# A ring of gathered rows with two turns instead of three

**Profiler page.** One profiled execution on the slowest core, in us unless ns is written; L12 is line 12 of the kernel. 1 busy time (PEld: TensorE's weight loads), 2 busy tenths in 40 slices (PEclk: granted clock), 3 DMA queues, 4 the chain that ended last, 5 costly groups with the idle time before them and its releaser, 6 DMA issues. The chain is left out here.

```text
span 5799.0 us, 92578 instructions
## 1 busy us (share of the span) xinstructions
PE 4025.3 (69%) x14064; PEld 2471.8 (43%) x14065; DVE 3488.8 (60%) x11985; ACT 1690.4 (29%) x5296; POOL 2699.2 (47%) x2292
## 2 busy tenths in 40 slices
PE   0877777789899999760774787466676664219990
PEld 0333434344477777550553444233333333206660
DVE  3665555556699999762345333577777777304443
ACT  0223333323232333210002231266666662001110
POOL 1116888854388888413012000577777771340006
PEclk9888898989899999865558998788877886559995
DMA  5336777754477777724323111344444440341114
GB/s 137 126 133 113 112 116 111 115 78 71 69 106 100 104 106 102 169 68 148 114 85 119 51 39 46 105 119 118 117 117 118 118 117 13 133 144 62 63 60 137
DMA packets 448370, 591.33 MB, mean 102 GB/s; under 512 B 68436, under 2 KB 376491, under 8 KB 447268
## 3 DMA queue, kind: packets, MB, share of 16 engines
q0 software_dynamic: 184000, 280.60, 28.0%
q1 hardware_dynamic: 236952, 285.24, 16.0%
q10 hardware_dynamic: 27360, 24.92, 1.2%
HBM read 328.75 MB, written 262.60 MB: 102 GB/s over the span
## 5 line engine op out<-in xcount | busy, mean ns | idle before, releaser
L648 POOL DMA_INDIRECT agg<-rows,idx x880 | 1437.0, 1633 | 529.5 <-ACT rows L626 265.3
L2510 POOL DMA_INDIRECT ring<-projected,ix x880 | 861.4, 979 | 850.5 <-ACT ix L2696 582.6
L2795 PE MATMUL pa<-weighted,one_hot 128*128 128x264 f32 x1760 | 711.3, 522 | 296.5 <-DVE weighted L2636 278.8
L661 PE MATMUL pr<-XN,mt 128*128 x1760 | 660.9, 465 | 26.7 <-ACT mt L632 0.7
L2795 PEld LDWEIGHTS pa<-weighted,one_hot 128*128 128x128 f32 x1760 | 348.6, 235 | 566.8 <-DVE weighted L2636 265.6
L1878 POOL DMA_INDIRECT y_in<-expert_out,expert_row x150 | 143.3, 956 | 854.6 <-PEq L1871 806.8
L626 ACT ACTIVATE rows<-pr 128x260 f32<-128x260 f32 x880 | 340.5, 387 | 564.8 <-POOLq L647 334.1
L865 PE MATMUL acc<-z,v 128*128 128x512 f32 (+1 forms) x1000 | 471.6, 581 | 29.7 <-DVE z L823 29.7
L632 ACT ACTIVATE mt<-pm 128x128 f32<-128x128 f32 x880 | 241.4, 274 | 621.5 <-PE pm L670 609.6
L2636 DVE TENSOR_TENSOR weighted<-ring,step_weight 128x264 f32<-128x264 f32 x880 | 364.7, 420 | 89.3 <-issue 81.2
L2645 DVE TENSOR_TENSOR XN<-pa,XN 128x264 f32 x880 | 376.4, 428 | 48.1 <-DVE XN L2645 32.7
(11 more groups left out here) (357 smaller groups left out, 6759.4 us busy)
## 6 DMA issues: line engine op xcount, KB each, us to landing
src_rows<-srows SPq DMA_DIRECT2D x110, 512.0 KB, 5.0
agg_in<-agg SPq DMA_DIRECT2D x40, 650.0 KB, 7.1
xi<-expert_in SPq DMA_DIRECT2D x190, 128.0 KB, 2.0
expert_out<-yo ACTq DMA_DIRECT2D x190, 128.0 KB, 1.7
expert_in<-zeros SPq DMA_DIRECT2D x47, 512.0 KB, 5.1
agg<-zeros SPq DMA_DIRECT2D x75, 260.0 KB, 2.3
agg<-rows,idx POOLq DMA_INDIRECT x880
ring<-projected,ix POOLq DMA_INDIRECT x880, 2.8
```

Of the source, the lines that this page charges most:

```text
L648: pool.indirect_dma_start(out=self.g.agg[a][:, :], out_offset=bass.IndirectOffsetOnAxis(ap=self.IDX[:, h, j:j + 1], axis=0), in_=self.R[:, ...
L661: pe.matmul(self.pr[:, j % 2, 0:GW], self.MT[:, j % 4, :], cut(self.g.XN, at * GW, [1, GW]), start=True, stop=True).then_inc(self.s_r, 1)
L2510: pool.indirect_dma_start(out=RG[:, b, j, :], out_offset=None, in_=flat(g.xp, 0, [XW, NP], [1, XW]), in_offset=bass.IndirectOffsetOnAxis(a ...
L2795: pe.matmul(pa[:, j % 4, 0:AW], OH[:, j % 4, :], PR[:, j % 4, :], start=True, stop=True).then_inc(s_pa, 1)
```

**Old kernel.**

| what | value |
|---|---|
| median of 3 runs | 5800.3 us |
| the profiled execution, its own time | 5800.81 us |
| its span in the profile | 5799.0 us |
| gathers into the ring (GpSimd), busy | 861.4 us, 880 of them |
| idle before these gathers | 850.5 us, of it 582.6 us before the first |
| one-hot matmuls `pa` (TensorE), busy | 711.3 us |
| weighing (VectorE), busy | 364.7 us |

**Reference program.**

```python
x_proj = (x @ W).reshape(n, H, D)                       # 8 heads of 32
alpha_src = jnp.einsum('nhd,hd->nh', x_proj, a_src)
e = alpha_src[row] + alpha_dst[col]
m = jax.ops.segment_max(e, col, num_segments=n)
e_exp = jnp.exp(e - m[col])
s = jax.ops.segment_sum(e_exp, col, num_segments=n)
att = e_exp / (s[col] + 1e-16)
out = jax.ops.segment_sum(att[:, :, None] * x_proj[row], col, num_segments=n)
```

**Modification.** The ring, and with it the buffers for indices, penalties, step weights and the carried state, has two turns instead of three. The turns are laid out in a loop body of two instead of three, with 27 rounds instead of 18; the last turn stays outside the loop. All else follows from the constant. `QUARTERS`, the order of the work and the number of gathers are as they were.

```diff
@@ -2409,7 +2409,7 @@
 
 QUARTERS = 4
 QB = U // QUARTERS
-RINGS = 3
+RINGS = 2
 ROUNDS = (TURNS - 1) // RINGS
 assert ROUNDS * RINGS == TURNS - 1 and ROUNDS >= 2
```

**Estimate beforehand.** The prediction took the gathers to set the pace, with a wait for the weighing of step 3 laid bare each turn: 5800 us plus 53 times 4.45 us (236 us) gives 6036 us, range 6012 to 6064 us.

**Outcome.** The kernel now needs 4.9% more time.

| | before | after |
|---|---|---|
| median time | 5803.69 us (4 runs, 5797.27 to 5809.09) | 6085.77 us (4 runs, 6085.56 to 6087.04) |
| span of the profiled execution | 5799.0 us | 6083.8 us |
| first to last start of the 880 gathers | 1128.3 us | 1406.9 us |

The ratio is 1.0487, with a 95% interval of 1.0469 to 1.0505: the ring of two turns is slower by 282 us. The stretch of the gathers alone is longer by 278.6 us, so nearly all of the loss lies in it.

A forecast was written before the change was run, and what follows sets the result against it.

The forecast's parts named there:

- the chain: Each turn: last gather, landing (2.8 us), scores, transpose, two scans, weighing of step 3, to about 4001.05 us; three turns hid it.
- the later groups of four: Gathers after a turn's first four: the second group starts at about 4006.5 us, needs step 7 (weighed from 4005.20), adds nothing.
- the consumers have slack: Engines using the gathered data keep up and wait; the scan of the next turn's scores sat idle 1.81 us.
- the restart of the gathers: GpSimd after the weighing of step 3: next gather 0.30 us later, at about 4001.35 us, 4.45 us later than before.
- the 236 us forecast: Total added wait on the path: turns 2 to 54, 53 times 4.45 us.
- gathers catch up after a pause: Gather queue: each turn wins back its 4.45 us, time stays at 5800 us; chance within 0.2% was 0.02.
- the wait for step 7: Second group's wait could bind too, by half a microsecond a turn, 6060 us; no chance of its own given.

**Why the prediction was right in its direction and too low in its size.**

The forecast was 6036 us, between 6012 and 6064 us; measured were 6085.77 us, above that range.

**The main cause.** In a ring of two turns the next turn's gathers overwrite the turn that is just being weighed. VectorE weighs step 3 of it only behind the first scans of the following turn, and those need that turn's last gather landed. So GpSimd, which sets the pace with 16 gathers of about 1.28 us a turn, stands still for 5.20 us in 53 of 55 turns where it stood still for 0.30 us before: 53 * 4.90 = 260 of the 278.6 us by which the stretch of the gathers grew. With the ring, its buffers and the loop body left at three turns and only this wait made as strict as with two, the kernel took 6080.68 us against 5807.84 us, ratio 1.0478 (1.0459 to 1.0497); the change itself has 1.0487 (1.0469 to 1.0505). So the wait makes the loss, and the shorter loop body and the fewer buffers make none that can be measured.

**What held.** The prediction said that the gathers bound this stage, named the chain (last gather, landing, scores, transpose, scans, weighing of step 3), put its end 5.41 us after the last gather's start, and counted 53 turns. The trace has 5.39 us in the turn shown (5.34 in the mean) and 53 pauses. It said that the later groups of four add nothing: step 7 was weighed by 4009.85 us, the second group started at 4011.40, four gathers and no new wait after the first. It said that the consumers have slack: VectorE waited 1.81 us for the next scores before and 5.29 us after, in the turns shown.

**The step that failed.** It was the restart of the gathers behind the weighing of step 3: "With the 0.30 us before a gather, the next one would start at about 4001.35, which is 4.45 us later than now." The 0.30 us is the interval between two gathers that follow each other without a wait. Behind a wait that really blocked, the gather started 0.81 us after the end of the weighing (4005.29 to 4006.10 us; 0.80 to 0.82 us in all 53 turns). That is 0.51 us more than the term had; the chain ahead of it was 0.07 us shorter in the mean. The delay of a turn was 4.90 us instead of 4.45, and 53 times 0.45 is 24 us: the term of the sum that was mis-sized. With five semaphore increments instead of one between the wait and the gather the pause grew by 0.32 us, so such instructions cost 0.08 us each behind a wait that blocked, and nothing to be seen where the wait had already passed: gathers there still followed at 0.30 us. The other 0.4 us or so was not taken apart. By the Trainium skill, "Perfetto Trace Analysis", section "Sequencer-only Instruction (DRAIN, etc)", neither the wait for a semaphore nor the travel of its update is in the profiled time of an instruction that the sequencer does alone. The trace agrees in so far as the 0.81 us has no row of its own.

**What the sum did not have.** Two small terms: the gathers took 11.5 us longer in all (872.9 against 861.4 us), and five single stops of 1.69 us, one in every eleven turns, added 7 us. With the 24 us they make the 43 us by which the stretch of the gathers outgrew the 236 us forecast. Of the 50 us between forecast and measurement, 7 us are left: 3.5 us that the kernel grew outside that stretch, and 3.7 us by which the kernel before measured more than the 5800 us of the forecast (5803.69 us), no more than runs of one kernel differ.

The longer gathers come from where they start. A gather that starts while VectorE weighs is held up by the weighing: with 0.35 us or more of it still to run, gathers took 1.22 us in the mean (79 in the kernel after, 10 before), with less than 0.15 us to run 0.95 us. Summed over the gathers that started in a weighing, the time above 0.95 us is 31 us after and 20 us before (174 gathers of 1.127 us, 217 of 1.042 us), which is about the 11.5 us.

**A wait that the prediction missed, and that cost nothing here.** It held that the chain to step 3 was all there is. ScalarE's copy of the indices for the next gathers also stands behind the landing, and ends at 4004.17 us in the turn shown, 1.1 us ahead of the weighing. With each gather waiting for its own step alone the kernel took 6022.9 us and paused 4.19 us for these indices; with the copy moved ahead alone it took 6076.3 us, the stretch of the gathers unchanged (1406.4 against 1406.9 us); with both it took 5878.0 us.

**The rivals that were named.** One was that gathers catch up after a pause. They did not: the fastest took 947 ns after and 949 ns before, and the idle time between them stayed at 0.30 us. The other was that the wait for step 7 binds as well and makes 6060 us; no second group had a pause, so the time lies above 6060 us for another reason, the restart.

**What to carry to other kernels.**

A ring hides a chain only if the producer still has work in it while the chain runs. So for each buffer, follow its release back: if the release stands, in its engine's list, behind something that waits for the newest load, the ring needs one turn more than counting buffers suggests, or the release must move ahead, or the wait be made finer.

When a wait is taken away, look for the one that ends just before it; here two ended 1.1 us apart, and removing the later one gave back 63.5 of the 278.6 us by which the stretch of the gathers had grown, both 199.7 us. And when costing a new wait, don't take the interval of instructions that flow: the restart behind a wait that blocks has its own price, which only a trace with such a wait shows.

**What the runs showed of the hardware that was not expected.**

- A gather restarted 0.81 us after the weighing that released it, where gathers that flow follow at 0.30 us; four more semaphore increments in between made that 1.13 us.
- A weighing holds up a gather that starts beside it. The second gather of a turn took 1.19 us in the mean in the kernel after, where in 48 of 53 turns it started with 0.39 us of the weighing of step 6 still to run, and 0.95 in the kernel before; started 0.3 us later (with five semaphore increments ahead of a group instead of one), with 0.10 us of that weighing left, it took 0.96 us. By the Trainium skill, "SBUF — State Buffer", section "SBUF: two separate sides", VectorE and GpSimd share a pair of ports, and a VectorE instruction in a two-port mode, or with two inputs in SBUF against a GpSimd instruction that reads SBUF, holds the pair to its end. The trace agrees: the weighing has both inputs in SBUF, a gather reads its row numbers there, and it takes longer by what is left of the weighing less about 0.12 us. The additions to the output, which have one input in PSUM, delayed none of the 197 gathers that started beside them in the kernel after (0.95 us in the mean, none above 1.0).
- With pauses in the stream of gathers, single stops of 1.69 us appeared once in eleven turns (five in the kernel after), and of 1.31 us once in nine with three turns in the loop body; the kernel before has none over 0.5 us. Their cause is open.
- TensorE's granted clock was 0.84 of full speed from 3900 to 4100 us before and 0.70 after, each the mean of stretches at its two levels, 1.2 and 2.4 GHz, with TensorE busy for 133.91 and 121.42 of the 200 us. The chain to the weighing of step 3 took no longer for it (5.00 and 4.98 us): in the turns shown its transposition ran at 1.2 GHz in both kernels (granted clock 0.50) and took 0.47 us in both, behind 1.48 us without work for TensorE before and 4.26 us after.
